# Second layer's expert rows: slot lists from marks on TensorE and gathers by block, instead of scatters into a table in DRAM

### Which function is being tuned?

```python
# layer 2: x = x + attn(xn) + ffn(xn), xn = layernorm(x), T = 1024, D = 256
def attn(x):                                   # _L1_attn_ref
    q, k, v = split(rms(x) @ w_qkv.T, 3)
    q, k = rms(q), rms(k)
    w = exp(k)
    y = sigmoid(q) * (cumsum(w * v, axis=1) / (cumsum(w, axis=1) + 1e-6))
    u, g = split(y @ w_swiglu.T, 2)            # 2 * 1024 columns
    return x + u * silu(g) @ w_out.T

def ffn(x):                                    # _L1_ffn_ref
    scores = sigmoid(x @ gate_w)               # 32 experts
    topk_w, topk_i = top_k(scores, 6)
    topk_w = topk_w / (sum(topk_w) + 1e-20)
    routed = sum over the 6 of topk_w * ((silu(x @ wg[e]) * (x @ wu[e])) @ wd[e])
    shared = (silu(x @ sg) * (x @ su)) @ sd
    return routed + shared
```

### What was edited?

The table `rows1`, its zero fill and the 48 scatters go. `xn` is written to DRAM once (`xn_rows1`). For each token and choice VectorE makes the number of its block and its row in the block, and from them marks: `row_hot` (one in 128) and `block_hot` (one in 80, times the token's number). 48 products of these, summed in one bank, give for each row of each block the token that it holds (`row_of`); a row that no token has gets 0. GpSimd then gathers each block's 128 rows from `xn_rows1`, up to five blocks ahead.

The shared units move ahead of the transposes of q, k, v. Of the chain that makes y only the scans stay ahead of the blocks; the rest is cut in 8 parts of 7 steps, one step beside each block (`y_step`), and the steps of the slots' weights follow it. The result gathers have room for all 8 columns and no longer wait for additions, and the first four additions stand one unit earlier.

```diff
@@ -227,58 +230,57 @@
...
-        h_hi, h_lo = (sb(f"h_{part}", 2, HALF, dt=F32R)[:] for part in ("hi", "lo"))
+        h_room = sb("h_room", 4 * HALF, dt=F32R)
+        h_hi, h_lo = (h_room[:, a * 2 * HALF:(a + 1) * 2 * HALF].rearrange("p (u t) -> p u t", u=2) for a in range(2))
...
-        qk = sb("qk", TT, 2 * D)
-        vv = sb("vv", TT * D)
-        thq = sb("thq", TT, D)
-        wk = sb("wk", TT, D)
-        wv = sb("wv", TT, D)
+        room1 = sb("room1", TT * TOP1 * D)
+        qk, vv, thq, wk, wv = (room1[:, a * TT * D:b * TT * D] for a, b in ((0, 2), (2, 3), (3, 4), (4, 5), (5, 6)))
+        yg1 = room1[:].rearrange("p (t k d) -> p t k d", t=TT, k=TOP1)
+        row_hot = h_room[:, 0:2 * TOP1 * P].rearrange("p (a k t) -> p a k t", a=2, k=TOP1)
+        block_hot = h_room[:, 2 * TOP1 * P:2 * TOP1 * P + TOP1 * BLOCKS].rearrange("p (k b) -> p k b", k=TOP1)
...
-        def flat(buf):
...
+        def rows(buf):
...
-        v_rows = vv[:].rearrange("p (c d) -> p c d", c=TT)
...
-        wcum, kvcum = flat(thq), flat(wk)
-        bx = flat(wv)[:, 0:RX * D].rearrange("p (r d) -> p r d", r=RX)
-        bxT = flat(wv)[:, RX * D:(RX + 2) * D].rearrange("p (a k t) -> p a k t", a=2, k=KD)
...
+        qk_rows, v_rows, thq_rows, wk_rows, wv_rows = (rows(buf) for buf in (qk, vv, thq, wk, wv))
...
+        wcum, kvcum = thq, wk
+        bx = wv[:, 0:RX * D].rearrange("p (r d) -> p r d", r=RX)
+        bxT = wv[:, RX * D:(RX + 2) * D].rearrange("p (a k t) -> p a k t", a=2, k=KD)
         by = vv[:, 0:RX * D].rearrange("p (r d) -> p r d", r=RX)
...
-        yg1 = flat(qk)[:, 0:2 * TOP1 * D].rearrange("p (a k d) -> p a k d", a=2, k=TOP1)
-
...
@@ -313,9 +315,6 @@
...
-            for i in range(SLOTS // T):
-                sp.dma_start(rows1[i * T:(i + 1) * T, :].rearrange("(p r) d -> p (r d)", p=P),
-                             pbd[:].rearrange("p c h t -> p (c h t)")).then_inc(s_z1, 16)
...
@@ -384,25 +383,15 @@
                 else:
                     sp.dma_start(wst[:, b, :], wsw[e - SH]).then_inc(s_dw[b], 16)
-            def block_load(n):
-                if n >= RX:
-                    sp.wait_ge(s_bT, n - RX + 1)
-                    sp.wait_ge(s_bx[n % RX], 16 * (n // RX))
-                sp.dma_start(bx[:, n % RX, :], rows1[n * P:(n + 1) * P, :]).then_inc(s_bx[n % RX], 16)
-
             def block_store(n):
                 sp.wait_ge(s_byc, n + 1)
                 sp.dma_start(y_rows1[n * P:(n + 1) * P, :], by[:, n % RX, :]).then_inc(s_bst[n % RX], 16)
+            sp.wait_ge(s_xn, 2 * TT)
+            sp.dma_start(xn_rows1.rearrange("(c p) d -> p c d", p=P), xn[:]).then_inc(s_xn1, 16)
             for e in range(4):
                 dense_load(e)
-            sp.wait_ge(s_t3, 12)
-            sp.wait_ge(s_scat, 16 * TT * (TOP0 + TOP1))
-            for n in range(RX):
-                block_load(n)
             for n in range(BLOCKS):
-                if n + RX < BLOCKS:
-                    block_load(n + RX)
                 block_store(n)
             for e in range(4, SH + ESW):
                 dense_load(e)
@@ -590,33 +583,34 @@
                 g.tensor_tensor(w_lo[k], wqkv_v[:, k, :], w_hi[k], ALU.subtract).then_inc(s_wl, 1)
             ln_power(2)
-            pool.wait_ge(s_xn, 2 * TT)
-            pool.wait_ge(s_slot, 2)
-            for c in range(TT):
-                for k in range(TOP1):
-                    g.indirect_dma_start(rows1, bass.IndirectOffsetOnAxis(ap=slot_i[:, c, k:k + 1], axis=0),
-                                         xn[:, c, :], None).then_inc(s_scat, 16)
-                if c == 1:
-                    pool.wait_ge(s_qms, 1)
-                    g.tensor_tensor(pw[:], ss[:], neg_half[:], ALU.pow).then_inc(s_qpw, 1)
+            pool.wait_ge(s_qms, 1)
+            g.tensor_tensor(pw[:], ss[:], neg_half[:], ALU.pow).then_inc(s_qpw, 1)
+
+            pool.wait_ge(s_xn1, 16)
+            pool.wait_ge(s_row, 1)
+            pool.wait_ge(s_t3, 12)
+            for n in range(BLOCKS):
+                if n >= RX:
+                    pool.wait_ge(s_bT, n - RX + 1)
+                    pool.wait_ge(s_bx[n % RX], 16 * (n // RX))
+                g.indirect_dma_start(bx[:, n % RX, :], None, xn_rows1,
+                                     bass.IndirectOffsetOnAxis(ap=row_of[:, n:n + 1], axis=0)).then_inc(s_bx[n % RX], 16)
             for i in range(RX):
                 pool.wait_ge(s_bst[i], 16 * (BLOCKS // RX))
-            pool.wait_ge(s_yh, 4)
+            pool.wait_ge(s_yh, 8)
             for t in range(TT):
-                if t >= 2:
-                    pool.wait_ge(s_yadd, (t - 1) * TOP1)
                 for k in range(TOP1):
-                    g.indirect_dma_start(yg1[:, t % 2, k, :], None, y_rows1,
+                    g.indirect_dma_start(yg1[:, t, k, :], None, y_rows1,
                                          bass.IndirectOffsetOnAxis(ap=slot_i[:, t, k:k + 1], axis=0)
-                                         ).then_inc(s_yg1[t % 2], 16)
+                                         ).then_inc(s_yg1[t], 16)
         @block.tensor
         def _(pe):
             mm = nc.tensor.matmul
             tr = nc.tensor.transpose
-            pe.wait_ge(s_c, 14)
+            pe.wait_ge(s_c, 16)
             pe.sem_inc(s_ys, 1)
@@ -957,24 +951,28 @@
...
-                if c == TT - 1:
-                    pe.wait_ge(s_eid, 1)
-                    mm(bank[4][0:1, 0:P], rsum[:, 0:1], ident[:], start=True, stop=True).then_inc(s_eidr, 1)
-
-            for i, (src, made) in enumerate(((thq, s_thw), (wk, s_thw), (wv, s_wvv))):
-                if i == 0:
-                    pe.wait_ge(s_qkve, TT)
-                    pe.wait_ge(s_slot, 2)
-                for q in range(4):
-                    pe.wait_ge(made, (2 * q + 2, 2 * q + 10, q + 1)[i])
-                    n = 4 * i + q
-                    if n >= 4:
-                        pe.wait_ge(s_t3e, n - 3)
-                    for k in range(KD):
-                        for c in range(2):
-                            o = (k * 2 + c) * P
-                            last = tr(bank[n % 4][:, o:o + P], src[:, 2 * q + c, k * P:(k + 1) * P], ident[:])
-                    last.then_inc(s_t3, 1)
+
+            for c in range(TT):
+                pe.wait_ge(s_hot, c + 1)
+                for k in range(TOP1):
+                    last = mm(bank[5][:, 0:BLOCKS], row_hot[:, c % 2, k, :], block_hot[:, k, :],
+                              start=c == 0 and k == 0, stop=c == TT - 1 and k == TOP1 - 1)
+                last.then_inc(s_list, 1)
+            pe.wait_ge(s_eid, 1)
+            mm(bank[4][0:1, 0:P], rsum[:, 0:1], ident[:], start=True, stop=True).then_inc(s_eidr, 1)
+
+            def transposed_qkv():
+                for i, (src, made) in enumerate(((thq_rows, s_thw), (wk_rows, s_thw), (wv_rows, s_wvv))):
+                    for q in range(4):
+                        pe.wait_ge(made, (2 * q + 2, 2 * q + 10, q + 1)[i])
+                        n = 4 * i + q
+                        if n >= 4:
+                            pe.wait_ge(s_t3e, n - 3)
+                        for k in range(KD):
+                            for c in range(2):
+                                o = (k * 2 + c) * P
+                                last = tr(bank[n % 4][:, o:o + P], src[:, 2 * q + c, k * P:(k + 1) * P], ident[:])
+                        last.then_inc(s_t3, 1)
             def dense_up(u):
                 e = u // 2
@@ -1006,9 +1004,14 @@
                         dense_up(u + 1)
                     dense_down(u)
+            pe.wait_ge(s_qkve, TT)
+            pe.wait_ge(s_slot, 2)
+            pe.wait_ge(s_eoff, 1)
+            pe.wait_ge(s_row, 1)
+            dense_units(0, SHARED)
+            pe.wait_ge(s_dh, SHARED)
+            transposed_qkv()
             pe.wait_ge(s_t3e, 12)
-            pe.wait_ge(s_eoff, 1)
-            dense_units(0, SHARED)
             w_gu = wres[:, 0:E1 * W1ROW]
             w_dn = wres[0:F1, 4 * F1:E1 * W1ROW]
@@ -1246,9 +1249,12 @@
             dense_hi(1)
             act.wait_ge(s_rqk, 1)
             for c in range(TT):
...
             for c in range(TT):
...
+            act.wait_ge(s_slot, 2)
+            for u in range(SHARED):
+                dense_silu(u)
             act.wait_ge(s_thw, 2 * TT)
             for i, dst in enumerate((thT, wcT, kvT)):
                 if i == 2:
@@ -1258,9 +1264,6 @@
                     act.wait_ge(s_t3, n + 1)
...
-            act.wait_ge(s_slot, 2)
-            for u in range(SHARED):
-                dense_silu(u)
             for e in (2, 3):
                 dense_hi(e)
@@ -1283,7 +1286,7 @@
...
-            act.wait_ge(s_yc, 1)
+            act.wait_ge(s_yc, 2)
             for s in range(-2, BLOCKS):
                 if s + 2 < BLOCKS:
                     block_xT(s + 2)
@@ -1682,24 +1683,38 @@
                 last = V.max(top[:, c, :], left[:, c, 0:E1])
             link(last)
```

(148 more changed lines are left out.)

6 lines of the change are left out of this document (3 added, 3 removed).

### What did one profiled run look like?

One profiled execution on the slowest core, in us unless ns is written; L12 is line 12 of the kernel. 1 busy time (PEld: TensorE's weight loads), 2 busy tenths in 40 slices (PEclk: granted clock), 3 DMA queues, 4 the chain that ended last, 5 costly groups with the idle time before them and its releaser, 6 DMA issues.

```text
span 1199.6 us, 18168 instructions
## 1 busy us (share of the span) xinstructions
PE 977.9 (82%) x5513; PEld 828.7 (69%) x5513; DVE 672.7 (56%) x1327; ACT 372.7 (31%) x1110; POOL 457.3 (38%) x437
## 2 busy tenths in 40 slices
PE   4658749899989989998997797886593658988994
PEld 4647539688878978896976585675483447777884
DVE  4397405654555465546647756752642955443586
ACT  2111323244324323431431431413264124444220
POOL 3167757035304612450463482411128710000375
PEclk8667969999989989999999898989686779999997
DMA  5700027046406613650651221100463234554433
GB/s 208 322 1 1 2 77 201 14 138 200 123 25 186 201 47 92 201 165 0 164 150 48 63 87 35 44 1 1 165 248 112 90 105 138 154 159 150 128 114 105
DMA packets 77083, 133.96 MB, mean 112 GB/s; under 512 B 12961, under 2 KB 48930, under 8 KB 75746
## 3 DMA queue, kind: packets, MB, share of 16 engines
q1 hardware_dynamic: 60674, 98.66, 25.5%
q0 software_dynamic: 16352, 34.59, 10.2%
HBM read 91.18 MB, written 42.03 MB: 111 GB/s over the span
## 4 chain that ended last, share of the span: by engine, by line
PE 53%; DVE 16%; issue 11%; POOL 10%; DMA 6%; ACT 3%; SPq 1%; DVEq 1%; POOLq 0%; ACTq 0%
PE bank L652 8%; PE bank L705 7%; POOL listed L497 6%; PE bank L730 5%; PE bank L777 5%; DMA wv<-rows 4%; PE bank L755 3%; PE bank L899 3%; PE bank L1032 2%; PE bank L799 2%; PE bank L870 2%; PE bank L694 2%; PE bank L719 2%; PE bank L802 2%; POOL qk L610 1%
## 5 line engine op out<-in xcount | busy, mean ns | idle before, releaser
L481 POOL DMA_INDIRECT room<-xn_rows,stage x138 | 126.2, 914 | 270.6 <-PE bank L694 235.3
L610 POOL DMA_INDIRECT qk<-y_rows,slot_i x48 | 49.0, 1020 | 174.4 <-issue 166.3
L705 PE MATMUL bank<-xgT,room 128*128 128x192 f32 x520 | 96.6, 329 | 0.7 <-ACT xgT L1104 0.7
L705 PEld LDWEIGHTS bank<-xgT,room 128*128 128x128 f32 x520 | 89.1, 192 | 6.0 <-issue 0.9
L539 POOL DMA_INDIRECT room<-y_rows,stage x64 | 64.0, 999 | 64.7 <-DVE acc L1494 45.9
L1476 DVE TENSOR_TENSOR masked<-bank,causal 128x256 f32<-128x256 f32 x128 | 53.4, 420 | 55.0 <-PE bank L755 54.7
L497 POOL DMA_INDIRECT listed<-token_id,slot_i x64 | 67.6, 1056 | 25.4 <-issue 19.2
L1165 ACT ACTIVATE th<-bank 128x512 f32<-128x512 f32 x32 | 19.1, 598 | 172.2 <-PE bank L652 169.1
L1483 DVE COPY y_sb<-bank 96x512 f32<-96x512 f32 x64 | 43.9, 687 | 48.2 <-PE bank L777 48.2
L870 PE MATMUL bank<-v_sb,masked 128*128 128x128 f32 x256 | 51.8, 290 | 22.9 <-DVE masked L1476 15.1
L1032 PE MATMUL bank<-wres,wv 128*128 x320 | 68.9, 339 | 0.2 <-ACT wv L1271 0.2
(11 more groups left out here) (288 smaller groups left out, 2625.0 us busy)
## 6 DMA issues: line engine op xcount, KB each, us to landing
room<-in_w SPq DMA_DIRECT2D x68, 384.0 KB, 3.8
y_rows<-y_sb SPq DMA_DIRECT2D x64, 192.0 KB
rows<-pbd SPq DMA_DIRECT2D x10, 1024.0 KB, 16.9
wres<-in_w SPq DMA_DIRECT2D x4, 2560.0 KB, 20.0
wv<-rows SPq DMA_DIRECT2D x80, 128.0 KB, 2.2
y_rows<-vv SPq DMA_DIRECT2D x80, 128.0 KB, 1.7
wvg_sb<-in_wvg SPq DMA_DIRECT2D x8, 512.0 KB, 5.6
wqks_sb<-in_wqks SPq DMA_DIRECT2D x8, 384.0 KB, 5.2
```

Of the source, the lines that this page charges most:

```text
L481: g.indirect_dma_start(xg[0:HC, slot, h, :], None, xn_rows, bass.IndirectOffsetOnAxis(ap=stage[0:HC, col + h:col + h + 1], axis=0)).then_i ...
L610: g.indirect_dma_start(yg1[:, t % 2, k, :], None, y_rows1, bass.IndirectOffsetOnAxis(ap=slot_i[:, t, k:k + 1], axis=0)).then_inc(s_yg1[t % ...
L705: last = mm(GU[:, gu * CAP:(gu + 1) * CAP], wex[:, slot, w:w + P], xgT[:, par, k, :], start=k == 0, stop=k == KD - 1)
```

### How long did it take before?

| what | value |
|---|---|
| time, median of 3 (lowest to highest) | 1198.19 us (1196.77 to 1199.46) |
| profiled execution: its own time, its span | 1201.47 us, 1199.6 us |
| PE busy over the span | 977.9 us, 82% |
| VectorE / ScalarE / GpSimd busy | 672.7 / 372.7 / 457.3 us |
| mean granted TensorE clock | 0.90 |
| TensorE idle before the transposes of `thq` at 913.96 us | 16.55 us |
| block stage 975 to 1110 us: PE busy in each 15 us | 12.5 to 14.6 us |
| last chain of 6 weighted additions on VectorE, at 1190.86 us | 3.09 us |
| last sums of banks on VectorE, at 1193.98 us | 2.48 us |

### Faster or slower?

The kernel now needs 3.2% less time.

| | time, median (lowest to highest) | ratio, 95% interval |
|---|---|---|
| before | 1198.48 us (1196.77 to 1199.46) | |
| changed | 1159.8 us (1157.21 to 1162.89) | 0.968 (0.9653 to 0.9706) |

The change makes the kernel 38.7 us faster. The profiled execution of the changed kernel spans 1157.6 us, 42.0 us less than that of before.

What follows compares the result with a forecast made beforehand. The prediction took three successive stretches of the last 300 us as the bound: way in 15, blocks 19, rest 8, zero fill 0, so 42 us less, 1156 us; it named 1158 for small waits, range 1146 to 1176.

Steps and rivals of the forecast that it cites:

- Blocks: forecast 19 us: The 80 blocks: 1.52 us each instead of 1.76, 121 us in all instead of 140.6, so 19 us less.
- average of 1.52 us a block: Block pace: 1.42 us without late loads, plus VectorE pushed a little by five register loads and 16 reciprocals; 121 us.
- y beside the blocks: In the blocks: 16 reciprocals of 0.84 us, moved there from the way in, push VectorE only a little.
- Way in: forecast 15 us: Up to the first gate/up products: scatters and reciprocals leave, blocks start near 958 us instead of 973.5, 15 us less.
- tanh: On the way in: still starts at 912.9 us, as the new lists take about 1.9 us for each of 8 columns.
- the 48 transposes: On the way in, after the shared units (to about 939 us) and with the scans: taken at 10 us.
- After the blocks: forecast 8 us: Rest: 48 gathers (63 us) hide behind 68 us of products; 77 us instead of 85.5, 8 us less.
- Ahead of the slots: forecast 0: The zero fill of 10 MB lies beside other work, so its removal gains 0.
- The feared gather pace: In the blocks: a gather issued beside VectorE's work costs 1.88 us plus 0.3, so 80 take 174 us, 34 more than before.
- The strongest other side: Rival for the blocks: slow gathers beside VectorE's work bring about 1209 us; held unlikely, with slower overall given 0.03.

### Why the time fell as forecast, and where single terms were off

**The main cause.** The kernel took 1159.8 us, 38.7 less than before; 1158 us was forecast, with 42 us of gain in its sum. The largest part of the gain is that the rows of the blocks are no longer loaded in SyncE's queue, where each load stood behind the store of a block that wasn't finished: that move alone, made in the kernel before, took the blocks from 139.7 to 116.9 us and the kernel to 1179.06 us. The gain has three parts, in three stretches that follow each other. In the profiled executions the blocks took 17.5 us less (139.7 to 122.2), the way from the slot numbers to the first gate/up product 12.0 us less (81.6 to 69.6), and the stretch after the blocks 8.1 us less (86.4 to 78.3).

**Blocks: forecast 19 us, measured 17.5.** The forecast read from the trace that a block without a late load follows the last after 1.42 us, where the average was 1.76, and took the loads as what would go. That is right. What made the loads late was not in the forecast, and is now shown: SyncE's queue held load and store in turn, and a store waits for a block's result. In the kernel before, SyncE waited 71.0 us at the stores and 0.6 us at the loads. When nothing but the queue of the loads was changed, from SyncE's to GpSimd's, with the scattered table and all else left, the blocks fell from 139.7 to 116.9 us and the kernel to 1179.06 us. GpSimd's queue didn't bring a load in faster (2.6 us from issue to landing, 2.2 us from SyncE's), so it is the place behind the stores that mattered. The gathers as such didn't speed up the blocks; the queue of their own did, and with direct loads from it the blocks were even 5.3 us shorter than in the changed kernel.
**What the average of 1.52 us a block missed.** The forecast spread 121 us over all blocks and gave VectorE's pushes and register loads the share above 1.42. The total was met (122.2), the content wasn't, so that the fit of the total is in part luck. VectorE's pushes cost nothing that could be measured (see the next paragraph), and 4.3 us come from gathers of rows that hold no token, which all read token 0. The last blocks are full of them. (An estimate: 6 choices of 1024 tokens fill 48 blocks, and half a block of padding for each of 32 experts makes 64, so some 16 of the 80 hold no token.) There a gather took 7.1 us from issue to landing, against 3.4 us in the middle of the stage. With the empty rows set to 128 different tokens it took 3.0 us there and 2.9 us in the middle, and the block stage 117.9 us; the time of the kernel, 1160.18 us, doesn't show the gain, as the part ahead of the slots varies by more. That reading one row over and over is slow is what the change of data shows; which part of the memory path makes it so is open.

**y beside the blocks: as forecast.** It was taken as nearly free, and it is: with the same chain ahead of the blocks the kernel took 1188.34 us and the block stage 28.7 us more. A reciprocal, forecast at 0.84 us, took about 0.97 us; with VectorE's own two operations for a block, 0.67 us, that is 0.2 us more than the block's 1.42 us, but only 16 blocks hold one. Taking y out didn't make the blocks faster: from the first down product to the last they took 117.8 us without y beside them and 117.0 us with it.

**Way in: forecast 15 us, measured 12.0; this step failed in one term.** The forecast let tanh start as long after the slots as before, with 1.9 us for each column of marks. It started 27.6 us after them instead of 21.0, because a column took 3.07 us: marks of 1.48 us and products of about 1.5 us took turns over one buffer. The products took that long at a granted clock of 0.50, TensorE's level of 1.2 GHz, with the engine idle between them; at 1.00, its level of 2.4 GHz, the same six products had taken 0.86 us and a column 2.43 us. A second buffer brought a column to 2.33 us at the low clock, tanh to 22.0 us after the slots, and the first gate/up product to 65.4 us.

That the way in still came close to the forecast has a reason on the other side: the 48 transposes, taken at 10 us, took 5.5 us. In the kernel before and in the changed one:

```profile
913.96 3.65 PE L976 MATMUL bank<-ident,thq 128*128 128x128 f32 x16 [16.55 <-ACT thq L1249]
```

```profile
941.23 5.48 PE L974 MATMUL bank<-ident,room 128*128 128x128 f32 x48
```

Before, TensorE had stood idle for 16.55 us ahead of them, the granted clock was 0.50 from 913 to 917 us, and the first 16 took 3.65 us; from 921 to 928 us it was 0.67, a mix of the two levels. In the changed kernel they came right behind the products of the shared units, the clock was 1.00 from 941 to 948 us, and 16 took a third of 5.48 us, 1.83 us: half as long. Against the forecast tanh and what hangs on it came 6.6 us late, the transposes won 4.5 us back, and the scans and the first block behind them took 10.4 us where 9 were left for them. So most of the miss was made good by a gain that the forecast hadn't seen, and that is luck.

**Both halves of the way in are needed.** With scatters into the table kept, and y beside the blocks, the first gate/up product came 79.8 us after the slots, since the last scatter ended about 73 us after them. In the kernel before, VectorE's chain of y and the sums of banks behind it ended at nearly the same time:

```profile
967.16 6.11 SPq L391 DMA_DIRECT2D wv<-rows  x6
968.57 2.47 DVE L1749 TENSOR_TENSOR acc<-acc,bank 128x512 f32<-128x512 f32 x4
```

The first load was issued at 967.16 us, once the last scatter had landed, and the last sum ended at 971.04 us. Taking away one of two waits that end within 4 us of each other gains next to nothing by itself: with scatters kept and y moved, the way in was 1.8 us shorter, not 12. The other way round, with the new lists but y ahead of the blocks, way in and blocks together took 220.5 us, where they had taken 221.3 us before, although no load stood behind a store any more.

**After the blocks: forecast 8 us, measured 8.1.** With room for two columns only, the gathers waiting for additions again and the first additions in their old places, the stretch took 86.6 us against 78.3, the kernel 1170.95 us: GpSimd waited 10.4 us for additions and VectorE 6.3 us for gathers, where in the changed kernel neither waited for the other. The 48 gathers took about 64 us (1082.75 to 1146.49), as forecast. Their slack is small: in the kernel with the scatters kept the last additions waited 2.0 us for them.

**Ahead of the slots: forecast 0.** The profiled executions differ there by 4.4 us (slots at 891.9 and 887.5 us). Over the profiled executions of eight kernels with nearly the same first part the slots came at 891.9 to 894.6 us in the three with the zero fill and at 887.5 to 894.1 us in the five without. The means are 893.2 and 891.1 us, so a share of the zero fill of some 2 us can't be told from the spread and stays open. Timed, the gain is 38.7 us, close to the 37.6 us of the three stages; 42 us was forecast for them.

**The feared gather pace didn't come.** The strongest other side had 80 gathers at 1.88 + 0.3 us each, and a time of about 1209 us. Beside VectorE's scans the first five did take 1.5 to 1.9 us each; beside the reciprocals and small steps of y they took 0.95 to 1.13 us. With the 0.30 us between two of them that is 1.25 to 1.43 us, where the forecast had 1.27 us and a block has 1.42 us. From 960 to 1060 us GpSimd stood idle until TensorE freed a buffer 63 times, 0.47 us on the average, 0.17 us more than the gap alone. So its pace wasn't the limit, but little is left.

### What carries over to other kernels?

A load that is issued by the same engine behind a store inherits the store's wait (SyncE waited 71.0 us at the stores here): if a queue waits long at stores and hardly at loads, give the loads a queue of their own before anything else, as that one move was worth 19 of 39 us here. When two independent chains end at nearly the same time, price the change that moves both, and expect nothing from one alone. Check what a padded index points at: here padding that names one row made the emptiest blocks the slowest.

### What did the hardware show that was not expected?

In the last blocks, where a gather of 128 rows of 1 KB reads one row again and again, it landed 7.1 us after its issue (median of 11); with 128 different rows 3.0 us (median of 15). Direct loads of the same size from GpSimd's queue landed after 2.6 us, from SyncE's after 2.2 us, and a direct load kept GpSimd 0.55 us where a gather kept it 0.95 to 1.13 us. Six products of 128x128 by 128x80 marks took 0.86 us at a granted clock of 1.00 and 1.50 us at 0.50.
